# Layer statistics of twelve row tiles moved into the end of attention, in a one-core cross-attention and expert-FFN kernel

## The diff under test

Twelve of the sixteen row tiles (three batches) are complete in `sum_scratch` before the last eight units. In the last two units SyncE loads these twelve tiles a second time, in four triples, into a part of `va` that is no longer read, and VectorE takes their statistics into `mv2`, which both blocks see. The gate weights are loaded, transposed and split in the first block, in room of buffers that are idle there. The last block takes one square root over the twelve tiles and one over the other four, loads row tile 0, then tiles 12 to 15, then 1 to 11, and normalises each tile two ahead of its transposes, between the splits. Declarations alone are cut from the diff.

```diff
@@ -106,6 +106,10 @@
         W13 = sb(whole, "W13", [P, E + 1, DC, 2, 2 * H], F16)
         W2 = sb(whole, "W2", [P, E + 1, HC, 2, D], F16)
 
+        mv2 = sb(whole, "mv2", [P, NT, 2], F32)
+        gwx = sb(whole, "gwx", [P, DC, 2, E], F16)
+        PRE = NT - ST
+
         with ExitStack() as st:
             flat13 = W13[:].rearrange("p e c w h -> p (e c w h)")
...
@@ -144,9 +148,13 @@
             w_scale = sb(st, "w_scale", [P, 1], F32)
             zrow = sb(st, "zrow", [P, 2, ROW // 4], F32)
             ob = sb(st, "ob", [P, 2, ST, G * HD], F32)
+            gwf = ot[:, 0:DC * E].rearrange("p (c e) -> p c e", e=E)
+            gw = wst[0:E, 0, 0:D]
+            pre = va[:, 0:PRE].rearrange("p n c -> p (n c)")[:, 0:3 * D].rearrange("p (i d) -> p i d", i=3)
             psS = [pb(st, f"psS{i}", [P, S], F32) for i in range(3)]
             psM = pb(st, "psM", [P, 2, 2, S], F32)
             psO = pb(st, "psO", [P, S], F32)
+            psG = psO[:, 0:DC * E].rearrange("p (c e) -> p c e", e=E)
             psT = psM[:].rearrange("p i a s -> p (i a s)").bitcast(F16).rearrange("p (i a k s) -> p i a k s", i=2, a=2, s=P)
 
...
@@ -212,6 +223,8 @@
                     for n in range(NT):
                         sp.dma_start(xin[:, n], x_rows[n * P:(n + 1) * P]).then_inc(s_in[n], 16)
 
+                    sp.dma_start(gw, gate_w).then_inc(s_gw, 16)
+
                     def store_part(b, a):
                         sp.wait_ge(s_evac[a], ST * (b + 1))
                         for plane in ((0, 2), (1,))[a]:
@@ -252,6 +265,16 @@
                         sp.wait_ge(s_mfree, m_at["out", u] + 1)
                         dst = sum_d[(b + 1) * S:(b + 2) * S, k * G * HD:(k + 1) * G * HD]
                         sp.dma_start(dst.rearrange("(t p) c -> p t c", p=P), ob[:, u % 2]).then_inc(s_store[u % 2], 16)
+
+                    def load_pre(first):
+                        if first == 0:
+                            sp.wait_ge(s_pv, ST * UN * (B - 1))
+                            for i in range(2):
+                                sp.wait_ge(s_store[i], 16 * (UN * (B - 1) // 2))
+                        for n in range(first, first + 3):
+                            if n >= 3:
+                                sp.wait_ge(s_bst2, n - 2)
+                            sp.dma_start(pre[:, n % 3], sum_d[S + n * P:S + (n + 1) * P, :]).then_inc(s_pre[n % 3], 16)
 
                     sp.wait_ge(s_ks, 1)
                     store_part(0, 0)
@@ -270,8 +293,12 @@
                             send_row(u + 1)
                         if u:
                             load_x(u)
+                        if u >= UNITS - 2:
+                            load_pre(6 * (u - UNITS + 2))
                         if u:
                             store(u - 1)
+                        if u >= UNITS - 2:
+                            load_pre(6 * (u - UNITS + 2) + 3)
                     store(UNITS - 1)
                     for i in range(2):
                         sp.wait_ge(s_store[i], 16 * (UNITS // 2))
@@ -338,6 +365,10 @@
                     for n in range(NT):
                         for a in range(NPART):
                             turn(n, a)
+                    pe.wait_ge(s_gw, 16)
+                    for c in range(DC):
+                        last = nc.tensor.transpose(psG[:, c], gw[:, c * P:(c + 1) * P], identf[0:E, 0:E])
+                    last.then_inc(s_gT2, 1)
                     for a in range(NPART):
                         pe.wait_ge(s_evac[a], NT)
                     for u in range(2):
@@ -347,6 +378,7 @@
                         if u == 0:
                             turn_max(0)
                     pe.wait_ge(s_va, NT + 1)
+                    pe.wait_ge(s_gwf, 1)
                     for i in range(STEPS):
                         u, t = i // ST, i % ST
                         if t == 0:
@@ -438,6 +470,24 @@
                         for t in range(ST):
                             for h in range(HALF):
                                 maximum(u, t, h)
+                        if u == 0:
+                            dve.wait_ge(s_gT2, 1)
+                            nc.vector.tensor_scalar_mul(gwf[:], psG, W_SCALE).then_inc(s_gwf, 1)
+                            dve.wait_ge(s_gwf, 1)
+                            nc.vector.tensor_copy(gwx[:, :, 0], gwf[:]).then_inc(s_gwh, 1)
+                            dve.wait_ge(s_gwh, 1)
+                            nc.vector.tensor_tensor(gwx[:, :, 1], gwf[:], gwx[:, :, 0], ALU.subtract).then_inc(s_gwx, 1)
+
+                    def stats_pre(first):
+                        for n in range(first, first + 3):
+                            dve.wait_ge(s_pre[n % 3], 16 * (n // 3 + 1))
+                            if n >= 4:
+                                dve.wait_ge(s_mv2, n - 3)
+                            nc.vector.bn_stats(bst[:, n % 4], pre[:, n % 3]).then_inc(s_bst2, 1)
+                        for n in range(first, first + 3):
+                            dve.wait_ge(s_bst2, n + 1)
+                            nc.vector.bn_aggr(mv2[:, n], bst[:, n % 4]).then_inc(s_mv2, 1)
+
                     for u in range(UNITS):
                         for t in range(ST):
                             for h in range(HALF):
@@ -445,6 +495,8 @@
                                     maximum(u + 2, t, h)
                                 if t == 2 and h == 0 and u:
                                     normalise(u - 1)
+                                if u >= UNITS - 2 and h == 0 and t % 3 == 0:
+                                    stats_pre(6 * (u - UNITS + 2) + t)
                     normalise(UNITS - 1)
 
                 @block.scalar
@@ -490,6 +542,8 @@
 
                     def copy_out(u):
                         act.wait_ge(s_pv, ST * (u + 1))
+                        if u == 0:
+                            act.wait_ge(s_gwx, 1)
                         if u:
                             act.wait_ge(s_mready, m_at["out", u - 1] + 1)
                         nc.scalar.activation(ot[:], psO[:], ACT.Copy).then_inc(s_ocopy, 1)
@@ -596,6 +650,7 @@
                         pool.wait_ge(s_turned[a], NT)
                     for b in range(B):
                         pool.wait_ge(s_stored[b], STORED)
+                    pool.wait_ge(s_gT2, 1)
                     fetch(0)
                     fetch(1)
                     for c in range(4):
...
@@ -741,8 +791,7 @@
                             sp.wait_ge(s_num, r - 1)
                         sp.dma_start(xt[:, r % 2], xs_d[N + r * P:N + (r + 1) * P, :]).then_inc(s_xt[r % 2], 16)
 
-                    sp.dma_start(gw, gate_w).then_inc(s_gw, 16)
-                    for n in range(NT):
+                    for n in [0, *range(PRE, NT), *range(1, PRE)]:
                         sp.dma_start(xr[:, n, 0:D], row_of(n)).then_inc(s_row[n], 16)
                     load_old(0)
                     load_old(1)
@@ -893,12 +942,7 @@
                                 n += 1
                         last.then_inc(s_y, 1)
 
-                    pe.wait_ge(s_gw, 16)
-                    for c in range(DC):
-                        last = nc.tensor.transpose(psG[:, c], gw[:, c * P:(c + 1) * P], identf[0:E, 0:E])
-                    last.then_inc(s_gT2, 1)
                     turn_x(0)
-                    pe.wait_ge(s_gwx, 1)
                     for i in range(ST):
                         q = job_of[i]
                         turn_x(q + 1)
@@ -944,10 +988,10 @@
 
                 @block.scalar
                 def _(act):
-                    def deviation(g):
-                        act.wait_ge(s_mv, ST * (g + 1))
-                        nc.scalar.activation(sdev[:, ST * g:ST * (g + 1)], mv[:, ST * g:ST * (g + 1), 1], ACT.Sqrt,
-                                             bias=eps[:]).then_inc(s_sdev, 1)
+                    def deviation(lo, hi):
+                        if lo:
+                            act.wait_ge(s_mv, hi - lo)
+                        nc.scalar.activation(sdev[:, lo:hi], mv2[:, lo:hi, 1], ACT.Sqrt, bias=eps[:]).then_inc(s_sdev, 1)
 
                     def high(q):
                         act.wait_ge(s_xT, q + 1)
@@ -982,20 +1026,20 @@
                         nc.scalar.activation(yo[:, k % 2], psY[k % 2][:], ACT.Copy, scale=wtc[:, r % 4]).then_inc(s_yo, 1)
 
                     act.wait_ge(s_cst, 1)
+                    deviation(0, PRE)
+                    high(0)
+                    deviation(PRE, NT)
                     act.wait_ge(s_zero, 1)
-                    deviation(0)
                     nc.scalar.activation(warm[:], eps[:], ACT.Silu)
                     for i in range(ST):
                         q = job_of[i]
-                        high(q)
+                        if i:
+                            high(q)
                         high(q + 1)
                         silu(i)
                         high(q + 2)
                         high(q + 3)
                         high_g(i)
```

(89 more changed lines are left out.)

## The program it belongs to

```python
x = x + xattn(layernorm(x), ctx, ctx)          # softmax(q k^T / 4) v, 32 query heads on 8 key heads
xt = layernorm(x).reshape(b * s, d)            # (x - mean) / sqrt(var + 1e-5), in each row
scores = sigmoid(xt @ gate_w.T)                # 8 experts
top_scores, top_idx = top_k(scores, 2)
top_scores = 2.5 * top_scores / (sum(top_scores) + 1e-20)
y_e = (silu(xt @ w1[e]) * (xt @ w3[e])) @ w2[e]
x = x + sum_over_top2(top_scores * y_e) + (silu(xt @ sw1) * (xt @ sw3)) @ sw2
```

## Where the time went without the edit

| | before |
|---|---|
| time, median of 3 (lowest to highest) | 853.89 us (853.53 to 854.14) |
| time of the profiled execution | 854.67 us |
| its span | 853.0 us |
| TensorE busy | 737.2 us (86%) |
| VectorE busy | 535.1 us (63%) |
| ScalarE busy | 453.3 us (53%) |
| GpSimd busy | 441.5 us (52%) |
| mean granted TensorE clock | 0.973 |
| span moved by DMA | 107.40 MB, mean 126 GB/s |

### One profiled run, no edit

The page is one execution under the profiler, slowest core; times in us unless marked ns, Lnnn a source line. Parts: engine busy times, 40 slices in busy tenths (PEclk is TensorE's granted clock), DMA queues, the critical chain, the costliest instruction groups (busy, mean ns, idle before and its releaser), DMA issues. The chain is left out here.

```text
span 853.0 us, 16255 instructions
## 1 busy us (share of the span) xinstructions
PE 737.2 (86%) x5776; PEld 358.7 (42%) x5776; DVE 535.1 (63%) x860; ACT 453.3 (53%) x864; POOL 441.5 (52%) x416
## 2 busy tenths in 40 slices
PE   2457999999999999999838698969999999999996
PEld 1321232222222232222215465635666666666663
DVE  8978999999999999999426666422223232232322
ACT  3533888888888888888833541212333233333331
POOL 5647999999899999989300004630222222222220
PEclk9999999999999999999977889988999999999999
DMA  7584454455545454453242104762354443444527
GB/s 246 156 238 133 134 148 139 139 140 139 137 134 153 130 148 141 128 147 102 62 136 112 38 25 169 261 216 50 75 96 79 82 94 76 89 85 79 97 38 246
DMA packets 84443, 107.40 MB, mean 126 GB/s; under 512 B 41880, under 2 KB 53720, under 8 KB 84304
## 3 DMA queue, kind: packets, MB, share of 16 engines
q1 hardware_dynamic: 66128, 56.35, 23.9%
q0 software_dynamic: 17664, 49.77, 22.1%
q10 hardware_dynamic: 576, 0.26, 0.1%
HBM read 60.45 MB, written 49.17 MB: 129 GB/s over the span
## 5 line engine op out<-in xcount | busy, mean ns | idle before, releaser
L406 DVE TENSOR_REDUCE nmax<-psM 128x2 f32<-128x1024 f32 x256 | 300.9, 1220 | 24.8 <-PE psM L297 24.5
L481 ACT ACTIVATE pr<-psS 128x512 f32<-128x512 f32 x512 | 276.2, 592 | 70.4 <-PE psS L320 67.9
L331 PE MATMUL psO<-pr,va 128*32 128x256 f32 x2048 | 165.1, 394 | 9.0 <-ACT ot L495 8.2
L802 POOL DMA_INDIRECT sum_scratch<-yo,num x39 | 60.7, 1557 | 206.6 <-ACT yo L982 190.0
L864 PE MATMUL psH<-W,xh 128*128 (+1 forms) x440 | 137.6, 320 | 3.5 <-issue 2.2
L864 PE MATMUL psU<-W,xh 128*128 (+1 forms) x440 | 137.6, 320 | 0.0
L297 PE MATMUL psM<-ks,qs 48*128 48x512 f16 x512 | 107.9, 402 | 28.3 <-DVE ob L420 20.1
L1044 DVE SCALAR_TENSOR_TENSOR gg<-psU,gg 128x352 f32<-128x352 f32 x55 | 28.8, 524 | 146.0 <-ACT gg L964 146.0
L964 ACT ACTIVATE gg<-psH 128x352 f32<-128x352 f32 x55 | 25.5, 464 | 169.0 <-PE psU L864 169.0
L320 PE MATMUL psS<-qs,ks 49*128 49x512 f16 x512 | 106.2, 389 | 0.0
L890 PE MATMUL psY<-W,gh 128*128 (+1 forms) x330 | 101.2, 389 | 4.1 <-ACT gh L970 2.4
(11 more groups left out here) (138 smaller groups left out, 890.4 us busy)
## 6 DMA issues: line engine op xcount, KB each, us to landing
wst<-in_L_ffn_w_dram POOLq DMA_DIRECT2D x32, 352.0 KB, 3.7
slots_in_scratch<-zrow POOLq DMA_DIRECT2D x32, 322.5 KB, 4.7
xt<-slots_in_scratch SPq DMA_DIRECT2D x39, 258.0 KB, 3.0
q_scratch<-W SPq DMA_DIRECT2D x24, 256.0 KB
qs<-q_scratch SPq DMA_DIRECT2D x64, 96.0 KB, 2.5
xr<-sum_scratch SPq DMA_DIRECT2D x19, 256.0 KB, 4.8
W<-in_x_dram SPq DMA_DIRECT2D x16, 256.0 KB, 8.3
ob<-in_x_dram SPq DMA_DIRECT2D x32, 128.0 KB, 2.8
```

Source lines behind the costliest of these rows:

```text
L331: last = nc.tensor.matmul(psO[32 * g:32 * g + 32, cols], va[:, u // UN * ST + t, k * VW:k * VW + 32], pr[:, t % 2, g, cols], start=(t == 0 ...
L406: nc.vector.tensor_reduce(to, psM[:, at % 2], AX.X, ALU.max, negate=True).then_inc(s_mfree, 1)
L481: nc.scalar.activation(pr[:, t % 2, g], psS[at % 3][:], ACT.Exp, scale=SCALE / Q_SCALE).then_inc(s_sfree, 1)
L802: nc.gpsimd.indirect_dma_start(out=sum_d, out_offset=bass.IndirectOffsetOnAxis(ap=num[:, r % 4].bitcast(U32), axis=0), in_=yo[:, (K_ROUTED ...
```

## A guess before measuring

Two serial stretches were taken to bound the kernel: last attention unit to first `up`, and `down` waiting for the next group's statistics, root and normalisation in three groups. Minus 8.7, 2.5 and 2.5, plus 5.1, gave 845.3 us, range 840.5 to 850.5.

## On the chip

Run time went down by 1.0%.

| | before | after |
|---|---|---|
| time, median of 4 (lowest to highest) | 854.01 us (853.53 to 854.16) | 845.85 us (842.33 to 847.42) |
| time of the profiled execution | 854.67 us | 846.13 us |
| its span | 853.0 us | 844.4 us |
| mean granted TensorE clock | 0.973 | 0.976 |
| ratio after / before | | 0.9900, 95% interval 0.9868 to 0.9931 |

The kernel became faster by 8.2 us (1.0%). Its own times spread over 5 us, so single microseconds are read from stretches of the traces, not from the totals.

What follows compares the result with a forecast made beforehand.

Steps and rivals of the forecast that it cites:

- five terms: Whole kernel: groups minus 8.7, faster TensorE minus 2.5, start of last block minus 2.5, end of attention 4.5 late, gate split 0.6.
- The main cause: First three groups of the last block: normalisation taken between the splits lets `down` follow `gl`, 2.9 us each, 8.7 in all.
- The clock: `down` in the first three groups: a shorter gap should keep TensorE faster (3.06 us there, 1.94 later), gaining 2.5 us.
- The start of the last block: Barrier to first `up`: row tile 1, sixth in the queue, lands about 446.5, `up` near 448.2 instead of 450.74, gaining 2.5 us.
- The end of attention: Last units: triples, about 5 us each, and stores wait in turn; last normalisation at about 439.5, 4.5 us late, barrier too.
- The split of the gate weights: Early in the kernel: splitting the gate weights there adds 0.6 us to VectorE.
- triples of 8 us: End of attention: competing loads push it out by 14 us or more, clock unchanged, about 857 us; slower given 0.08.

## Afterwards

### Why the prediction was right, and which of its terms were not

The forecast was 845.3 us, and the kernel took 845.85 us, after 854.01. The direction and the main cause held. Of its five terms one was right, one had the right size by another path than it named, two were too small and one should not have been there; other changes were missing. That the total came within a microsecond is luck: in the first trace of the changed kernel the clock (1.8 us more than forecast), a faster first `up` (0.9), an earlier attention (1.5) and a split of the gate weights at no cost (0.6) made up for a later end of attention (1.7), a longer way behind the fourth `gate` (1.4) and 1.6 us from the first scatter of the slots to the end. In a second series the same kernel gained 11.0 us (844.11 against 855.08).

**The main cause: the statistics and the square root stood between a tile's gated product and its `down`.** Before, TensorE's program had the next group's first transposes ahead of `down`, and these waited for statistics, root and normalisation of that group. In the first group, from the `gate` product on VectorE to the first matmul of `down` (`psY`), before:

```profile
457.18 0.52 DVE L1044 SCALAR_TENSOR_TENSOR gg<-psU,gg 128x352 f32<-128x352 f32 x1 [5.09 <-ACT gg L964]
...
462.16 1.11 PE L837 MATMUL psXT<-identf,xr 128*128 128x128 f32 x4 [3.23 <-DVE xr L1035]
...
463.32 1.01 PE L890 MATMUL psY<-W,gh 128*128 128x512 f16 x2
```

and after:

```profile
458.32 0.53 DVE L1090 SCALAR_TENSOR_TENSOR gg<-psU,gg 128x352 f32<-128x352 f32 x1 [3.77 <-ACT gg L1008]
...
461.70 0.59 PE L939 MATMUL psY<-W,gh 128*128 128x512 f16 x2 [0.58 <-DVE gl L1095]
```

Before, it took 6.14, 6.15 and 6.15 us in the three groups; after the change it takes 3.38, 3.38 and 3.33. That is 8.35 us; the forecast said 8.7. A kernel that keeps the statistics away but normalises at the old place, behind the second split, needs 3.61 us: 7.6 of the 8.35 us come from moving the statistics and roots, 0.7 from normalising two tiles ahead. The forecast named only the place of the normalisation and did not tell the two apart.

**The clock: right in kind, too small.** The forecast counted 2.5 us for a TensorE that stays fast. From the first matmul of `down` to the next `gate`, the three groups took 7.95, 7.73 and 9.21 us before and 6.86 us each after: 4.31 us. These are the windows of the first group before the change and after it (columns: window, its length, then the busy time and count of PE, PEld, DVE, ACT and POOL, the granted clock, the DMA share and GB/s), before:

```profile
458.00:460.00 2.00, 0.65 (x11) 0.34 (x9) 2.00 (x5) 1.98 (x3) 0.00 (x0) 1.00 0.00 0
460.00:462.00 2.00, 0.00 (x0) 0.00 (x0) 1.56 (x5) 1.10 (x3) 0.00 (x0) 1.00 0.00 0
462.00:464.00 2.00, 1.84 (x14) 1.36 (x15) 1.54 (x5) 1.41 (x3) 0.00 (x0) 0.54 0.03 8
464.00:466.00 2.00, 2.00 (x7) 0.77 (x6) 0.63 (x1) 0.00 (x0) 0.00 (x0) 0.61 0.00 0
```

and after:

```profile
458.00:460.00 2.00, 1.72 (x26) 1.24 (x23) 1.63 (x4) 1.90 (x4) 0.00 (x0) 1.00 0.01 2
460.00:462.00 2.00, 1.37 (x18) 0.91 (x15) 2.00 (x5) 0.60 (x1) 0.00 (x0) 1.00 0.04 12
462.00:464.00 2.00, 2.00 (x13) 1.09 (x12) 0.77 (x3) 0.00 (x0) 0.00 (x0) 1.00 0.00 0
```

Before, TensorE did 0.65 us of work in the 4 us from 458 to 462, and then `down` ran at a granted clock of 0.54 to 0.61, that is partly at 1.2 GHz; after, it did 3.09 us in the same 4 us (the first 0.3 us of `down` among them), and the clock stayed at 2.4 GHz. So the three groups gave 12.66 us (43.33 to 30.67), 1.5 more than the 11.2 of the forecast, and a second trace of the changed kernel gave 30.67 again. Where the clock still falls, it costs a group as much as before: with the normalisations at the old place, one of three groups had a `down` of 3.28 us and was 1.67 us longer than the others; in the kernel before the three groups lost 1.09, 0.87 and 2.35 us of this kind.

**The start of the last block: right in size, by another path.** The forecast said 2.5 us from the barrier to the first `up`, since row tile 1, sixth in the queue, has to be waited for. From the first row load to the first `up` matmul it took 12.18 us before (the gate weights' load counted as the first) and 9.52 after: 2.66 us. But the load of row tile 1 did not set that time. The chain of waits after leads through the fourth load (row tile 14), its statistic and that of row tile 15, and the aggregates, which stand ahead of the normalisation of row tile 1 in VectorE's program:

```profile
444.86 4.39 DMA xr<-sum_scratch
...
449.28 0.69 DVE bst L1067
...
450.95 0.44 DVE xr L1081
```

VectorE went from the aggregates to that normalisation without a wait for a load, in the second trace too. The `up` itself then took 0.9 us less up to its `gate`, since more of it ran at the higher clock: its matmuls came 0.29 us apart for the first 4.6 us before and for the first 2.9 us after, and 0.15 us apart behind that. The forecast did not have that.

**The end of attention: right in kind, too small, and its time of day right by luck.** The forecast had the last normalisation 4.5 us late, at 439.5 us, and the trace has it at 439.60. But attention ran 1.5 us ahead in that trace, so the delay is 6.2 us there and 7.0 in a second one. The step that failed is the count of about 5 us for a triple of loads with its statistics as the price of the whole round. The last round, from one normalisation to the next, took 7.1 us: 1.2 us to the store behind the normalisation, 0.4 to the loads, 5.3 from the first issue of the triple to its last statistic (VectorE idle 3.40 of them), and 0.1 to the end of the aggregates. The triple itself was sized well there (the four took 5.3 to 5.7 us in the first trace, 5.2 to 6.8 in the second); the normalisation and the store that stand in the same loop were not in the price. From the first issue of the last triple (434.11) to its first statistic (437.06) it took 2.95 us. The Trainium skill's page "DMA: Bandwidth & Descriptors", section "Anatomy of one DMA — SWDGE (gpsimd) path", gives a fixed cost of about 2.0 us plus the bytes at 436 GB/s for GpSimd's path, which makes an estimate of 2.6 us for 256 KB; the trace, on SyncE's queue, is 0.35 us above it.

That the loop is the main cause, and not the load on DMA or VectorE, is shown by the same twelve loads and statistics issued so that three of the four triples wait for no store: the stretch between the last four normalisations fell from 31.34 to 26.89 us, against 25.17 before the change. The 1.72 us that are left weren't traced to a cause. With the early loads and statistics left out altogether (and with them the second layer norm of twelve row tiles) it was 25.16, and the kernel took 838.66 us against 844.11 in the same series. So the change gives back some 6 us of a gain of about 16 us in the last block up to the fourth `gate`.

**The split of the gate weights: no cost.** The forecast added 0.6 us to VectorE. The three instructions are there (64.55 to 65.16 us), but VectorE was waiting for TensorE's next scores at that moment: its idle time ahead of the next maximum fell from 1.02 to 0.48 us, and that maximum started at 65.65 us, as before (65.69).

**What the forecast lacked.** After the fourth `gate`, the way to the first scatter of the slots became 1.4 us longer in both traces of the changed kernel, as the next `up` ran at 1.2 GHz for part of its time (granted clock 0.50 from 494 to 496 us). It isn't a fixed price of the change: that way took 21.19 and 21.18 us there and 21.26 without the early loads, but 19.89 with the loads in another order and 19.86 with the normalisations at the old place, where the granted clock stayed at 1.00 over that `up`, and 19.81 in the kernel before. What decides it wasn't isolated. Nor was the scatter of the remaining stretches: from the slots' first scatter to the end, the two traces of the changed kernel differ by 3.7 us, and the kernel before moved between 851.88 and 855.92 us in the second series.

The way that could have made the kernel slower, triples of 8 us, did not come about: the longest triple took 6.8 us from its first issue to its last statistic, in the second trace, and the last round took 7.1 us with store and normalisation in it.

### What to carry to other kernels

Look at what an in-order program puts between a result and its consumer: here moving statistics and a root, work for other engines, off that path was worth 2.5 us a group, and keeping TensorE at its higher clock 1.4 us a group more. Moving work into idle time of an engine was not free here, because its loads shared a queue with stores that wait for that engine; count the whole loop (load, work, store, next load), and issue the loads that need no store ahead of the stores: the order alone was worth 4.45 us. Then look for idle time that is itself a wait: the gate split cost nothing because VectorE was waiting for TensorE there.

### What the runs showed of the hardware

The clock does not fall in every group with the same gap. With the normalisations at the old place, TensorE waited 1.16 us for a normalisation in each of three groups, with the same 3.61 us from `gate` to `down`, and `down` took 1.96, 3.28 and 1.96 us.

At the start of attention, the matmuls of the probabilities with `va` took 1.08 us for eight at first, and 0.64 later. The first eight that took 0.64 us began at 84.19 us in the kernel before, at 80.54 in the first trace of the changed kernel and at 82.31 in its second, at 80.56 with the loads in another order, at 82.19 with the normalisations at the old place and at 82.44 without the early loads. The lead of attention over the kernel before is, in the same order of kernels, 1.49, 0.60, 1.44, 0.73 and 0.45 us: the earlier, the larger. So the lead goes with the time at which these matmuls become faster, and that time differs between two traces of one kernel; what sets it wasn't tried. That it is TensorE's clock is read from these lengths alone, as the windows give a granted clock of 1.00 from 74 us on. The Trainium skill's page "TensorE: Matmul & The Clock Gate", section "What's actually happening", has the point of the rise vary from run to run for the same kernel; the two traces, with 80.54 and 82.31 us, fit that.
